# Reciprocal degrees sent through DRAM, and a new order of the steps, in a two-layer graph convolution

**Profile.** How to read it: one execution, slowest core, us unless ns; L and a number is a source line. 1 busy time by engine, 2 the same in 40 slices (tenths; PEclk the granted TensorE clock), 3 DMA queues, 4 the chain that set the end, 5 groups by cost and what they waited for, 6 DMA issues and landing times.

```text
span 167.3 us, 3221 instructions
## 1 busy us (share of the span) xinstructions
PE 147.0 (88%) x964; PEld 115.3 (69%) x964; DVE 138.6 (83%) x338; ACT 111.4 (67%) x212; POOL 116.4 (70%) x141
## 2 busy tenths in 40 slices
PE   0058797999999999999999999999999999997931
PEld 0056476787877787878788787877787878785610
DVE  0373879798999999898989898999999897978641
ACT  3072858595959687777869595959597777863520
POOL 2334759788787787878788788787887878747330
PEclk9999999999999999999999999999999999999996
DMA  4998080900929375664848291929384542020222
GB/s 114 351 350 281 18 298 6 291 25 16 298 68 269 107 209 173 155 221 81 299 77 293 73 297 46 272 78 277 103 238 138 175 148 63 0 63 0 67 63 63
DMA packets 26481, 25.77 MB, mean 154 GB/s; under 512 B 1120, under 2 KB 18272, under 8 KB 26464
## 3 DMA queue, kind: packets, MB, share of 16 engines
q1 hardware_dynamic: 25344, 25.17, 49.4%
q10 hardware_dynamic: 1120, 0.39, 0.9%
HBM read 21.37 MB, written 4.19 MB: 153 GB/s over the span
## 4 chain that ended last, share of the span: by engine, by line
PE 79%; issue 6%; POOL 5%; DVE 4%; DMA 2%; ACT 1%; POOLq 1%; DVEq 0%
PE agg_ps_l L251 17%; PE agg_ps_l L257 16%; PE v_ps_l L268 16%; PE v_ps_l L273 9%; PE deg_ps L308 5%; PE h_ps L323 4%; PE deg_ps L300 4%; PE h_ps L330 4%; PE h0T_ps L316 4%; DMA x_all<-in_x_dram 2%; DVE mask L494 1%; POOL rstd L608 1%; POOL nT_lo_l L627 1%; ACT expT_l L428 1%; POOLq L70 1%
## 5 line engine op out<-in xcount | busy, mean ns | idle before, releaser
L627 POOL TENSOR_TENSOR nT_lo_l<-nT_l,nT_hi_l 128x512 fp32r<-128x512 f32 x32 | 41.8, 1306 | 21.0 <-ACT nT_hi_l L420 12.3
L251 PE MATMUL agg_ps_l<-mask,h_hi 128*128 128x512 f32 x128 | 37.1, 412 | 0.1
L257 PE MATMUL agg_ps_l<-mask,h_lo 128*128 128x512 f32 x128 | 34.7, 393 | 0.0
L615 POOL TENSOR_TENSOR h_lo<-h,h_hi 128x512 fp32r<-128x512 f32 x16 | 24.8, 1548 | 13.6 <-ACT h_hi L405 13.6
L494 DVE TENSOR_SCALAR mask<-adj_in 128x1024 fp32r<-128x1024 int32 x32 | 27.3, 893 | 2.5 <-DMA adj_in<-in_adj_dram 2.3
L257 PEld LDWEIGHTS agg_ps_l<-mask,h_lo 128*128 128x128 f32 x128 | 23.9, 188 | 4.7 <-DVE h_lo L471 0.2
L251 PEld LDWEIGHTS agg_ps_l<-mask,h_hi 128*128 128x128 f32 x128 | 23.1, 192 | 4.8 <-issue 0.5
L398 ACT ACTIVATE h<-x_all,shift,rstd 128x128 f32<-128x128 f32 x64 | 26.2, 481 | 0.0
L420 ACT ACTIVATE nT_hi_l<-nT_l 128x512 fp32r<-128x512 f32 x32 | 20.1, 629 | 8.1 <-DVE nT_l L478 8.0
L621 POOL TENSOR_TENSOR h1T_lo<-h1T,h1T_hi 128x512 fp32r<-128x512 f32 x16 | 23.7, 1479 | 2.1 <-ACT h1T_hi L415 2.1
L428 ACT ACTIVATE expT_l<-v_ps_l,bias 128x512 f32<-128x512 f32 x32 | 21.8, 681 | 4.2 <-PE v_ps_l L273 3.5
(11 more groups left out here) (55 smaller groups left out, 259.3 us busy)
## 6 DMA issues: line engine op xcount, KB each, us to landing
adj_in<-in_adj_dram SPq DMA_DIRECT2D x16, 1024.0 KB, 6.1
x_all<-in_x_dram SPq DMA_DIRECT2D x16, 256.0 KB, 6.2
out_dram<-out_sb SPq DMA_DIRECT2D x16, 256.0 KB, 2.5
weights<-in_L_gnn_w_rel_dram ACTq DMA_DIRECT2D x2, 128.0 KB, 5.0
weights<-in_L_gnn_w_root_dram ACTq DMA_DIRECT2D x2, 64.0 KB, 5.9
bias_in<-in_L_gnn_b_dram ACTq DMA_DIRECT2D x2, 0.5 KB, 6.6
```

Source lines behind the costliest of these rows:

```text
L251: nc.tensor.matmul(agg_ps[layer][:], h_hi[:, k, :], mask[b.parity][:, k, :], start=(k == 0), stop=False)
L257: mm = nc.tensor.matmul(agg_ps[layer][:], h_lo[:, k, :], mask[b.parity][:, k, :], start=False, stop=(k == K - 1))
L615: nc.gpsimd.tensor_tensor(h0_lo[:], h0[:], h0_hi[:].bitcast(F32), ALU.subtract).then_inc(h0_lo_done, 1)
L627: nc.gpsimd.tensor_tensor(nT_lo[layer][:], nT[layer][:], nT_hi[layer][:].bitcast(F32), ALU.subtract).then_inc(n_lo_done[layer], 1)
```

**Timings so far.**

| | before |
|---|---|
| median of 3 runs | 171.66 us (169.21 to 173.4) |
| the profiled execution's own time | 169.11 us |
| span of the profile | 167.3 us |
| PE, PEld busy | 147.0 us (88%), 115.3 us (69%) |
| DVE busy | 138.6 us (83%) |
| ACT, POOL busy | 111.4 us (67%), 116.4 us (70%) |
| DMA | 25.77 MB, 154 GB/s |
| chain that ended last | PE 79%, issue 6%, POOL 5%, DVE 4%, DMA 2% |

**Task.**

```python
masks = [(adj == 1) & (adj != 1), adj == 1]
deg = maximum(masks.sum(axis=2), 1.0)[..., None]
def conv(x, w_rel, w_root, b):
    out = einsum('bnd,de->bne', x, w_root) + b
    for r in range(2):
        agg = einsum('bij,bid->bjd', masks[r], x) / deg[r]
        out = out + einsum('bjd,de->bje', agg, w_rel[r])
    return out
h = maximum(layernorm(x), 0.0)              # x: (16, 512, 128), adj: (16, 512, 512)
h = elu(conv(h, w_rel1, w_root1, b1))
return x + elu(conv(h, w_rel2, w_root2, b2))
```

**Patch.**

- From batch 2 on the row of reciprocals is made by two transfers: SyncE writes the 512 values to a DRAM tensor and reads them back into all 128 partitions. Batches 0 and 1 keep the transposes and the copy.
- The columns of `deg_ps` are taken in another order of the nodes (four neighbours lie on one partition), so that the 512 values are contiguous in DRAM.
- The order of the work is new on every engine, with a written-out start; masks are made a step earlier.
- The adjacency has three buffers, the mask and `rdeg_row` four, most other tiles two; x has a semaphore for each batch.
- Layer 2's middle pass of the ELU goes from VectorE to ScalarE, with the sign turned: `relu(1 - exp(v))`, and then the negative ELU as a minimum, which the last operation subtracts from x.
- Weights are loaded from SyncE's queue, not ScalarE's.

```diff
+    ADJ, MASKS, TWO = 3, 4, 2
+    PROMPT = 2
...
             def store(b):
+                wait(sp, out_done, b + 1)
+                sp.dma_start(out_rows[b], out_sb[b % TWO][:]).then_inc(out_stored[b % TWO], 16)
+            def save_rdeg(b):
+                sp.wait_ge(rdeg_done, b + 1)
+                sp.dma_start(rdeg_all[b].rearrange("(q c) -> q c", c=K), rdeg[b % TWO][:]
+                             ).then_inc(rdeg_saved[b % TWO], 16)
+            def spread_rdeg(b):
+                sp.wait_ge(rdeg_saved[b % TWO], 16 * transfers(b, TWO))
+                wait(sp, n_done[1], b - MASKS + 1)
+                sp.dma_start(rdeg_row[b % MASKS][:], rdeg_all[b:b + 1, :].to_broadcast([P, N])
+                             ).then_inc(rdeg_row_loaded[b % MASKS], 16)
+            def step(s):                         # SyncE
+                if PROMPT <= s < BATCHES:
+                    save_rdeg(s)
+                if has(s - 4):
+                    store(s - 4)
+                if PROMPT <= s < BATCHES:
+                    spread_rdeg(s)
+                if has(s + 3):
+                    load_adj(s + 3)
+                if has(s + 6):
+                    load_x(s + 6)
...
+            def sum_degrees(b):                  # TensorE
+                pe.wait_ge(mask_done, b + 1)
+                wait(pe, deg_done, b)
+                wait(pe, rdeg_row_done, min(b, PROMPT))
+                halves = mask[b % MASKS][:].bitcast(BF16).rearrange("p k (q c t) -> p k c q t", c=K, t=2)
...
+            def step(s):                         # TensorE, each guarded by has(...)
+                aggregate_lo(1, s - 1, h1_lo, h1_lo_done)
+                root_hi(1, s - 1, h1T_hi, h1T_hi_done)
+                aggregate_lo(0, s + 1, h0_lo, h0_lo_done)
+                root_lo(1, s - 1, h1T_lo, h1T_lo_done)
+                sum_degrees(s + 2)
+                transpose_h2(s - 2)
+                transpose_h0(s + 2)
+                transpose_h1(s)
+                rel_hi(1, s - 1)
+                root_hi(0, s + 1, h0T_hi, h0T_hi_done)
+                rel_lo(1, s - 1)
+                root_lo(0, s + 1, h0T_lo, h0T_lo_done)
+                rel_hi(0, s + 1)
+                aggregate_hi(1, s, h1_hi, h1_hi_done)
+                rel_lo(0, s + 1)
+                aggregate_hi(0, s + 2, h0_hi, h0_hi_done)
...
+            def clip_exp_of_layer_2(b):          # ScalarE
+                act.wait_ge(exp_done[1], b + 1)
+                nc.scalar.activation(expT[1][:], expT[1][:], ACT.Relu, bias=1.0, scale=-1.0
+                                     ).then_inc(clipped_done[1], 1)
...
+            def step(s):                         # VectorE, each guarded by has(...)
+                make_mask(s, 1)
+                clip_exp_of_layer_1(s - 2)
+                divide_by_degree(1, s - 3)
+                elu_of_layer_1(s - 2)
+                clamp_degree(s)
+                invert_degree(s)
+                divide_by_degree(0, s - 1)
+                make_mask(s + 1, 0)
+                statistics(s + 3)
+                rest_h1(s - 2)
+                add_x(s - 4)
+                minus_elu_of_layer_2(s - 3)
+                mean_and_variance(s + 2)
+                rest_h0T(s)
```

More of the change, by code:

```diff
@@ L58, in graph_block_kernel, with has @@
     K = N // P
-    HALF = K // 2
-    FIRST, LAST = -2, BATCHES + 1
-    assert D == P and N == K * P and K % 2 == 0 and BATCHES % 2 == 0
+    assert D == P and N == K * P and K % 2 == 0
+    ADJ, MASKS, TWO = 3, 4, 2
+    PROMPT = 2
     WEIGHT_LOADS = 3
+    EMPTY_REL, REL, ROOT = 0, 1, 2
     adj_rows = adj.rearrange("b (k p) j -> b p k j", p=P)
+    x_rows = x.rearrange("b (k p) d -> b p k d", p=P)
     out_rows = out.rearrange("b (k p) d -> b p k d", p=P)
-    x_rows = x.rearrange("b (k p) d -> b p k d", p=P)
+    rdeg_all = nc.dram_tensor("rdeg_all", [BATCHES, N], F32).ap()
+    def has(b):
+        return 0 <= b < BATCHES
     with ExitStack() as ctx:
@@ L72, in sb, with sbs @@
             return ctx.enter_context(nc.sbuf_tensor(name, shape, dt))
+        def sbs(name, count, shape, dt):
+            return [sb(f"{name}{i}", shape, dt) for i in range(count)]
         def psum(name, shape, dt):
@@ new lines, in graph_block_kernel @@
+        shift = sbs("shift", TWO, [P, K], F32)
+        h0 = sbs("h0", TWO, [P, K, D], F32)
+        h0_hi = sbs("h0_hi", TWO, [P, K, D], F32R)
+        h0_lo = sbs("h0_lo", TWO, [P, K, D], F32R)
+        h0T_hi = sbs("h0T_hi", TWO, [P, N], F32R)
+        h0T_lo = sbs("h0T_lo", TWO, [P, N], F32R)
+        h1_hi = sbs("h1_hi", TWO, [P, K, D], F32R)
+        h1_lo = sbs("h1_lo", TWO, [P, K, D], F32R)
+        h1T = sbs("h1T", TWO, [P, N], F32)
+        h1T_hi = sbs("h1T_hi", TWO, [P, N], F32R)
+        h1T_lo = sbs("h1T_lo", TWO, [P, N], F32R)
@@ L119, in graph_block_kernel @@
         deg = sb("deg", [P, K], F32)
-        rdeg = sb("rdeg", [P, K], F32)
-        rdeg_row = [sb(f"rdeg_row{i}", [P, N], F32) for i in range(2)]
-        out_sb = [sb(f"out_sb{i}", [P, K, D], F32) for i in range(2)]
+        rdeg = sbs("rdeg", TWO, [P, K], F32)
+        rdeg_row = sbs("rdeg_row", MASKS, [P, N], F32)
+        out_sb = sbs("out_sb", TWO, [P, K, D], F32)
         agg_ps = [psum(f"agg_ps_l{i}", [P, N], F32) for i in range(2)]
@@ L155, in graph_block_kernel @@
         stats_done = sem("stats_done")
+        deg_summed = sem("deg_summed")
         deg_done = sem("deg_done")
         rdeg_done = sem("rdeg_done")
[L158 to L169, removed]
+        rdeg_spread = sem("rdeg_spread")
+        rdeg_row_done = sem("rdeg_row_done")
+        rdeg_saved = [sem(f"rdeg_saved{i}") for i in range(TWO)]
+        rdeg_row_loaded = [sem(f"rdeg_row_loaded{i}") for i in range(MASKS)]
+        minus_bias_done = sem("minus_bias_done")
         h0_transposed = sem("h0_transposed")
@@ L172, in graph_block_kernel, with transfers @@
         h2_transposed = sem("h2_transposed")
-        rdeg_spread = sem("rdeg_spread")
-        def exists(batch):
-            return not isinstance(batch.value, int) or 0 <= batch.value < BATCHES
+        out_done = sem("out_done")
         def wait(eng, semaphore, count):
-            if not isinstance(count, int) or count > 0:
+            if count > 0:
                 eng.wait_ge(semaphore, count)
[L184 to L194, removed]
         def x_block(b, k):
-            return x_all[:, bass.ds(b.value * K + k, 1), :]
+            return x_all[:, b * K + k, :]
+        def transfers(b, buffers):
+            return len(range(b, PROMPT - 1, -buffers))
         block = ctx.enter_context(nc.Block())
@@ L217, in store @@
-            def store(b):
[L218 to L228, removed]
@@ L231, in _, with load_weights @@
-            run_steps(sp, step, {-2: lambda: load_x(Batch(0, 0, 0))})
-            for stored in out_stored:
-                sp.wait_ge(stored, 16 * BATCHES // 2)
+                wait(sp, mask_done, b - ADJ + 1)
+                sp.dma_start(adj_in[b % ADJ][:], adj_rows[b]).then_inc(adj_loaded[b % ADJ], 16)
+            def load_weights(layer):
+                rel, root, b = ((w_rel1, w_root1, b1), (w_rel2, w_root2, b2))[layer]
+                sp.dma_start(weights[:, layer, EMPTY_REL:REL + 1, :], rel.rearrange("r d e -> d r e")
+                             ).then_inc(weights_loaded[layer], 16)
+                sp.dma_start(weights[:, layer, ROOT, :], root).then_inc(weights_loaded[layer], 16)
+                sp.dma_start(bias_in[:, layer:layer + 1], b.rearrange("(p a) -> p a", a=1)
+                             ).then_inc(weights_loaded[layer], 16)
@@ new lines, in step @@
+            def step(s):
[9 more added lines that the diff above has]
+                    load_x(s + 6)
+            load_x(0)
+            load_adj(0)
+            load_x(1)
+            load_weights(0)
+            load_adj(1)
@@ L236, in _ @@
+            load_weights(1)
+            load_x(2)
+            load_x(3)
+            load_adj(2)
+            load_x(4)
+            load_x(5)
+            for s in range(BATCHES + 4):
+                step(s)
+            for i in range(TWO):
+                sp.wait_ge(out_stored[i], 16 * BATCHES // TWO)
         @block.tensor
@@ L241, in multiply_empty_relation @@
                 pe.wait_ge(constants_set, 1)
+                wait(pe, bias_done, layer)
                 nc.tensor.matmul(v_ps[1][:, layer:layer + 1], weights[:, layer, EMPTY_REL, :], zeros[:],
@@ L245, in aggregate_hi @@
             def aggregate_hi(layer, b, h_hi, h_hi_done):
-                wait(pe, n_done[layer], b.value)
-                pe.wait_ge(h_hi_done, b.value + 1)
+                wait(pe, n_done[layer], b)
+                pe.wait_ge(h_hi_done, b + 1)
+                pe.wait_ge(mask_done, b + 1)
                 for k in range(K):
-                    nc.tensor.matmul(agg_ps[layer][:], h_hi[:, k, :], mask[b.parity][:, k, :],
+                    nc.tensor.matmul(agg_ps[layer][:], h_hi[b % TWO][:, k, :], mask[b % MASKS][:, k, :],
@@ L252, in aggregate_hi @@
```

(263 more changed lines are left out.)

391 lines of the change are left out of this document (138 added, 253 removed).

**Estimate beforehand.** The prediction took TensorE as the limit: about 0.6 to 0.7 us saved a batch, over 13.4 batches some 9 us, takes 171.66 us to about 162.5 us. It predicted 162 us, range 157 to 168.

**After the run.** The edit cost 2.0% of the run time.

The changed kernel took 172.88 us (171.86 to 175.69, 4 runs) against 170.44 us before (169.07 to 173.4), medians of all runs; the ratio is 1.0201, 95% interval 1.0117 to 1.0286. It is slower, by 1 to 3%; whether by more than 2% these runs leave open. Ratios compare the faster executions of each kernel alone, and a profiled one can be among the slower (175.69 us here), so what waits for what is read from profiles, and the sizes of whole kernels from the timed runs.

What follows compares the result with a forecast made beforehand.

Steps and rivals of the forecast that it cites:

- TensorE bounds the kernel: Where the change acts: TensorE is busy without a gap from 30 to 150 us, at 8.93 us a batch.
- 0.6 to 0.7 us a batch are removed: TensorE's stream loses the spread of the reciprocals and small waits, some 9 us over 13.4 batches.
- The sum: Per batch on TensorE: 0.41 us spread, 0.2 us lost to idle weight load, 0.1 us small waits; about 0.6 to 0.7.
- About 6 to 8 us are there: In VectorE's order, time between the inversion and the row's use, for two transfers in series; store lands after 2.5 us.
- The named way to the other side: SyncE holds the row's read behind an old store; division waits, period about 9.3 us, time about 177; slower: chance 0.06.
- The start and the end stay nearly as long: Outside the steady part: about 47 us with latencies in series, nearly unchanged.

**Why the prediction was wrong.**

The prediction had 162 us: TensorE the limit, 0.6 to 0.7 us a batch taken off its work, and a row of reciprocals that is back from DRAM before it is needed. Measured were 172.88 us.

Main cause: the change took 0.65 us a batch off TensorE's stream (0.41 us of it the transposes) and gave back 0.96 us in two places. Its degree sums read every fourth column of the mask, which lengthens 16 weight loads a batch from 96 to 162 ns and the sums from 0.41 to about 1.0 us; and its division waits for a row that comes through DRAM late, behind the 1 MB adjacency. With the trip left out and neighbouring columns in the sums, the rest of the change as it is, a batch took 8.29 us in place of 9.25 us (8.94 us before the change), and the kernel 161.20 us in place of 172.88 us.

- **"TensorE bounds the kernel" and "0.6 to 0.7 us a batch are removed": right, but for the trip.** With both costs out of the way the step fell from 8.94 to 8.29 us without a gap on TensorE, and the time to 161.20 us where 162 us were predicted for the change. The new order, the extra buffers and ScalarE's middle pass together do what was counted on; what each of them is worth no run tells. The idea that they hold the kernel up is refuted by that run. In the changed kernel itself TensorE does wait, for what the late row holds up.
- **The sum left out a term: wrong.** It counted the transposes that went away and put the new order of the columns in the degree sums, which the diff shows, at nothing. On an engine without gaps the operand's new access pattern is a change of work, +0.58 us a batch against -0.41 (0.59 us between the steps with either order of columns, both without the trip: 8.88 and 8.29 us). The kernel before with the new columns alone took 179.27 us against 170.05 us; its step grew by 0.44 us, which is 5.3 us of that over 12 steps; most of the rest lay ahead of batch 3, where TensorE ran some microseconds at half its clock. Without the trip but with the new columns the changed kernel's step is 8.88 us, hardly under the 8.94 us of before, and its time 168.11 us. A weight load now takes one 2-byte value from each 16 bytes, where it took four: 162 against 96 ns. The Trainium skill, "Advanced Engine Details and Errata", section "SBUF Cachelines", says that SBUF has 16-byte lines, that accesses to the same line run at full performance, and that at least two hits on a line are needed to absorb the access latency. The trace agrees with the direction; the section does not speak of weight loads, and no run here tried another distance.
- **"About 6 to 8 us are there" for a trip of twice 2.5 us: wrong in size.** The store's 2.5 us in the profile before was measured where little else was under way, and it was applied to transfers that go out into the adjacency's traffic. The write of 2 KB landed after 5.1 us in the median of the changed kernel's stretch from 60 to 130 us, the read after 5.3 us, together 10.4 us. With neighbouring columns, the trip in place and no adjacency loaded from batch 6 on they were 1.6 and 4.0 us, and the kernel took 161.80 us. One write landed 5.6 us after its issue, behind an adjacency that had landed just ahead of it, 8.7 us after its own. The Trainium skill, "DMA: Bandwidth & Descriptors", section "Queues, rings and completion order", says that each DMA engine takes the descriptors of one queue's ring in order. That write agrees, though sharing of the engines would look alike.
- **The named way to the other side came close, partly by luck.** The prediction's own rival put a period of about 9.3 us, and 177 us, on a read that is held behind the store of an old batch and lands after 6.2 us; the profile shows 9.25 us. But its terms were others than the measured ones: 2.5 us for the write, which took 5.1, and 6.2 us for the read, which took 5.3; and the columns, which it did not have, are part of the 9.25 us (8.94 us with neighbouring ones). The hold is the smaller part: with the read ahead of the store (and neighbouring columns) 168.07 us were measured, ratio 0.9802 to the kernel before, against 169.83 us and 0.9963 with the hold. The write ends late by itself. The chance of 0.06 given to a slower kernel was too small, since the main term stood in the profile: 6.2 us for a load that follows an adjacency in the same queue.
- **The two costs hide each other.** Taking away only the trip saved 4.8 us, only the columns 3.1 us, both 11.7 us. The mean steps say the same: 9.25 us with both costs, 8.88 without the trip, 8.94 with neighbouring columns, 8.29 with neither. The columns are worth 0.59 us a step where no trip stands beside them and 0.31 us where it does.
- **"The start and the end stay nearly as long": right, by the kernel without both costs.** What lies ahead of batch 3's degree sum and behind the start of batch 15's took 31.8 + 28.3 us there and 37.3 + 22.7 us in the kernel before: the new pipeline gets going sooner and takes longer to run out. In the changed kernel's profile they were 33.5 + 29.4 us. There the granted clock fell to 0.5 (1.2 GHz) after TensorE had stood nearly 2 us, waiting for VectorE's bias. The kernel without both costs had a stretch at 0.5 too and still took 161.20 us, so this does not decide the outcome; no run isolates it.

**What to carry to other kernels.**

When a layout is turned so that a transfer becomes contiguous, look at who now reads with a stride: on the limiting engine 16 weight loads a batch that took 66 ns longer each cost 0.58 us, more than the 0.41 us of the saved transposes. Price a small transfer by what is under way when it goes out, not by the median of one that goes out alone; here a chain of write, wait, read behind a 1 MB load took about 10 us, and under 6 us where that load was left out. And when two limits lie within a few per cent, take both away at once before judging either.

**What the runs showed of the hardware.**

- A weight load of 128 bf16 columns took 96 ns (median) with columns 4 bytes apart and 162 ns with columns 16 bytes apart.
- A write of 2 KB from SBUF to DRAM took 1.4 to 6.3 us to land in the changed kernel, by what was under way; the spread of one 2 KB row to 128 partitions took 3.7 us at its shortest in the changed kernel, more than the 2.4 us of storing 256 KB.
- The granted clock of the changed kernel around its start, by windows (length, then PE, PEld, DVE, ACT, POOL busy; then the granted clock, where 1.00 is 2.4 GHz and 0.50 is 1.2 GHz):

```profile
19.00:21.00 2.00, 0.26 (x2) 0.00 (x0) 2.00 (x4) 0.80 (x3) 1.41 (x1) 1.00 1.05 372
...
23.00:25.00 2.00, 2.00 (x20) 1.68 (x19) 1.66 (x8) 0.55 (x2) 1.69 (x4) 0.50 1.03 349
...
27.00:29.00 2.00, 2.00 (x7) 1.58 (x6) 2.00 (x7) 1.13 (x2) 1.89 (x2) 0.50 0.42 49
```

TensorE stood in most of the first window and then, from about 22 to 29 us, ran at half its clock, with work to do.
